# Node numbering of a four-layer graph network kernel: node n in partition n/25, tile n mod 25

### What does this kernel compute?

```python
h = relu(layernorm(x)); x = x + L0(h)   # segment_sum(w * (h @ W)[dst], src) + b
h = relu(layernorm(x)); x = x + L1(h)   # two gcn_conv of width 512 between layer norms, plus h @ Ws
h = relu(layernorm(x)); x = x + L2(h)   # two weighted gcn_conv of width 256
h = relu(layernorm(x)); x = x + L3(h)   # edge scores, softmax over src, weighted sum over dst
...
# gcn_conv: dis = rsqrt(degree); out = segment_sum(dis[src] * w * dis[dst] * (x @ W)[src], dst) + b
```

### What does the change do?

The node of partition p in tile t is p * 25 + t, in place of t * 125 + p. The view `(p t) f -> p t f` is used for the load of x, for all tables and for the output; one partition's 25 rows are then one run in DRAM. The slot computation takes local = n / 25 and tile = n mod 25. `layer_norm` stores its table (used for layer 1's alone) with five DMAs of five tiles. For that the layer-1 rows lie packed at the end of acc (`acc1`) and have 258 columns, the last one zero, in place of 257. Scratch tiles of the side work move inside acc. A ScalarE activation of one column is issued before the wait for x, ahead of layer norm 0's loop.

```diff
--- before.py
+++ after.py
@@ -155,7 +155,7 @@
 
 
         table0 = dram("table0", (NODES, D))
-        table1 = dram("table1", (NODES, D + 1))
+        table1 = dram("table1", (NODES, D + 2))
         table2 = dram("table2", (NODES, H))
         table3 = dram("table3", (NODES, D))
         table4 = dram("table4", (NODES, D))
@@ -223,10 +223,12 @@
         arrived = [sem(f"arrived{r}") for r in range(GROUP)]
         passes = [0]
 
+        def by_tile(table):
+
+            return table.rearrange("(p t) f -> p t f", t=TILES)
+
         def node_rows(table, t, lo, hi):
-            if isinstance(t, int):
-                return table[t * P:(t + 1) * P, lo:hi]
-            return table[bass.ds(t * P, P), lo:hi]
+            return at(by_tile(table), t, lo, hi)
 
 
 
@@ -381,10 +383,10 @@
 
                 link(dve, nc.vector.tensor_copy(node_f, nodes_i))
 
-                link(dve, nc.vector.tensor_scalar(tmp, node_f, 1.0 / P, 0.5 / P - 0.5, ALU.mult, ALU.add))
+                link(dve, nc.vector.tensor_scalar(tmp, node_f, 1.0 / TILES, 0.5 / TILES - 0.5, ALU.mult, ALU.add))
                 link(dve, nc.vector.tensor_scalar(tmp, tmp, ROUND, None, ALU.add))
-                link(dve, nc.vector.tensor_scalar(hi, tmp, ROUND, None, ALU.subtract))
-                link(dve, nc.vector.scalar_tensor_tensor(local, hi, -float(P), node_f, ALU.mult, ALU.add))
+                link(dve, nc.vector.tensor_scalar(local, tmp, ROUND, None, ALU.subtract))
+                link(dve, nc.vector.scalar_tensor_tensor(hi, local, -float(TILES), node_f, ALU.mult, ALU.add))
 
                 for b in range(TILES):
                     nc.vector.scalar_tensor_tensor((mask, tmp)[b % 2], hi, float(b), ones_e, ALU.is_equal, ALU.mult,
@@ -541,10 +543,10 @@
                     @block.sync
                     def _(sp):
                         table, buf, w = store
-                        with sp.Fori(0, TILES) as t:
-                            sp.wait_ge(applied, t + 1)
-                            sp.dma_start(node_rows(table, t, 0, w), at(buf, t, 0, w)).then_inc(stored, 16)
-                        sp.wait_ge(stored, 16 * TILES)
+                        for t in range(0, TILES, 5):
+                            sp.wait_ge(applied, t + 5)
+                            sp.dma_start(by_tile(table)[:, t:t + 5, 0:w], buf[0:P, t:t + 5, 0:w]).then_inc(stored, 16)
+                        sp.wait_ge(stored, 16 * (TILES // 5))
 
 
 
@@ -771,6 +773,8 @@
                 act.dma_start(wa_b[:, 0:D], L3_wa.broadcast_to([128, D])).then_inc(loaded_w, 16)
 
 
+                act.wait_ge(const_ready, 5)
+                nc.scalar.activation(ssq[:, 0:1], ones[0:P, 0:1], ACT.Copy)
                 act.wait_ge(loaded_x, 16)
                 with act.Fori(0, TILES) as t:
                     nc.scalar.activation(at(hbuf, t, 0, D), at(x, t, 0, D), ACT.Copy, scale=-1.0 / D, accum_out=col(mean, t))\
@@ -834,7 +838,7 @@
                 sp.dma_start(dst_i, dst_in.rearrange("(p c) -> p c", p=P)).then_inc(loaded_e, 16)
                 sp.dma_start(src_i, src_in.rearrange("(p c) -> p c", p=P)).then_inc(loaded_e, 16)
                 sp.dma_start(wgt, ew_in.rearrange("(p c) -> p c", p=P)).then_inc(loaded_e, 16)
-                sp.dma_start(x[0:P, :, :], x_in.rearrange("(t p) f -> p t f", p=P)).then_inc(loaded_x, 16)
+                sp.dma_start(x[0:P, :, :], by_tile(x_in)).then_inc(loaded_x, 16)
                 for tile, w, k in weights:
                     sp.dma_start(tile[:, :, :], w.rearrange("(k p) n -> p k n", k=k)).then_inc(loaded_w, 16)
                 sp.wait_ge(pad_ready, REC)
@@ -1198,8 +1202,9 @@
             return nc.vector.tensor_tensor(at(x, t, 0, D), o, at(x, t, 0, D), ALU.add)
 
 
-        aside_hot = acc[0:P, 0:8, D + 2:D + 2 + SLOTS]
-        aside_part = acc[0:P, 8:16, D + 2:D + 2 + SLOTS]
+        acc1 = aflat[:, TILES * (H - D - 2):TILES * H].rearrange("p (a b) -> p a b", a=TILES)
+        aside_hot = aflat[0:P, 0:8 * SLOTS].rearrange("p (a b) -> p a b", a=8)
+        aside_part = aflat[0:P, 8 * SLOTS:16 * SLOTS].rearrange("p (a b) -> p a b", a=8)
         aside_chunk = flat[0:P, 6000:6000 + 4 * CHUNKS].rearrange("p (a b) -> p a b", a=4)
 
         def permute(name, values, into):
@@ -1353,11 +1358,12 @@
         with nc.Block() as block:
             @block.vector
             def _(dve):
-                nc.vector.tensor_copy(acc[0:P, :, D], dis1)
+                nc.vector.tensor_copy(acc1[0:P, :, D], dis1)
+                nc.vector.memset(acc1[0:P, :, D + 1:D + 2], 0.0)
                 nc.vector.memset(tile_in[:, :, D + 1:D + 2], 1.0)
-        layer_norm("ln1b", hbuf, acc, D, ACT.Identity, scale=dis1, store=(table1, acc, D + 1))
-        sum_over_edges(table1, D + 1, aside=(skip_path(), weights_d), epilogue=keep_weights)
-        project("l1p", acc, 2, w11, H, None,
+        layer_norm("ln1b", hbuf, acc1, D, ACT.Identity, scale=dis1, store=(table1, acc1, D + 2))
+        sum_over_edges(table1, D + 2, dest=acc1, aside=(skip_path(), weights_d), epilogue=keep_weights)
+        project("l1p", acc1, 2, w11, H, None,
                 lambda t, o: nc.scalar.activation(at(acc, t, 0, H), o, ACT.Gelu), on_scalar=True,
                 aug=b11_r, scale=dis1, store=(table2, acc, H),
                 touch=lambda t: nc.vector.tensor_scalar(at(acc, t, 0, H), at(acc, t, 0, H), col(dis1, t), None, ALU.mult))
@@ -1563,7 +1569,7 @@
         with nc.Block() as block:
             @block.sync
             def _(sp):
-                sp.dma_start(table_src.rearrange("(t p) f -> p t f", p=P)[:, :, 0:WPT], acc[0:P, :, 0:WPT])\
+                sp.dma_start(by_tile(table_src)[:, :, 0:WPT], acc[0:P, :, 0:WPT])\
                     .then_inc(ps_stored, 16)
                 sp.wait_ge(ps_stored, 16)
 
@@ -1835,7 +1841,7 @@
                 run_steps(dve, 8, 6, step)
 
         out_stored = sem("out_stored")
-        out_rows = out.rearrange("(t p) f -> p t f", p=P)
+        out_rows = by_tile(out)
         with nc.Block() as block:
             @block.sync
             def _(sp):
```

### Where does the old version spend its time?

The page is one execution under the profiler, slowest core; times in us unless marked ns, Lnnn a source line. Parts: engine busy times, 40 slices in busy tenths (PEclk is TensorE's granted clock), DMA queues, the critical chain, the costliest instruction groups (busy, mean ns, idle before and its releaser), DMA issues. The chain is left out here.

```text
span 4856.3 us, 84123 instructions
## 1 busy us (share of the span) xinstructions
PE 4307.9 (89%) x14285; PEld 2488.1 (51%) x14286; DVE 3247.0 (67%) x9215; ACT 1572.4 (32%) x5824; POOL 3107.4 (64%) x3148
## 2 busy tenths in 40 slices
PE   1999899957999988888978889898988999889997
PEld 0666555524555422222453333433336888767785
DVE  5676899977888667776345555655554666568885
ACT  5533222232233100000230000100016777667775
POOL 2885677746777447774027777577745777557774
PEclk9999999978999999999985555655569999999998
DMA  2100233323333357774023333333323333267775
GB/s 81 29 2 8 80 103 103 103 70 99 103 103 103 86 158 209 210 210 141 0 63 105 105 105 98 96 105 105 105 75 112 104 104 104 79 171 203 207 206 164
DMA packets 212823, 536.34 MB, mean 110 GB/s; under 512 B 57349, under 2 KB 88287, under 8 KB 212758
## 3 DMA queue, kind: packets, MB, share of 16 engines
q0 software_dynamic: 173600, 492.91, 36.6%
q1 hardware_dynamic: 35338, 41.28, 2.7%
q10 hardware_dynamic: 3820, 1.43, 0.1%
HBM read 501.79 MB, written 33.38 MB: 110 GB/s over the span
## 5 line engine op out<-in xcount | busy, mean ns | idle before, releaser
L898 POOL DMA_INDIRECT G<-table,stage x2080 | 1999.2, 961 | 1146.2 <-issue 631.5
L965 PE MATMUL bank<-G,sel 128*125 128x256 f32 (+2 forms) x4160 | 1925.2, 556 | 211.1 <-DMA G<-table,stage 101.7
L965 PEld LDWEIGHTS bank<-G,sel 128*125 128x125 f32 x4160 | 793.3, 231 | 1450.9 <-DVE sel L912 586.0
L999 DVE TENSOR_TENSOR acc<-bank,acc 125x257 f32 (+2 forms) x1248 | 639.6, 512 | 431.8 <-PE bank L965 390.6
L1219 PE MATMUL bank<-G,acc 125*128 125x416 f32 x1600 | 700.9, 519 | 85.3 <-ACT acc L1255 82.9
L870 ACT ACTIVATE stage<-src_idx 128x4 int32 (+1 forms) x416 | 82.6, 201 | 1502.3 <-PE bank L965 1464.3
L898 POOL DMA_INDIRECT G<-table_src,stage x416 | 405.9, 976 | 198.2 <-issue 106.7
L1255 ACT ACTIVATE acc<-acc,G 125x128 f32<-125x128 f32 x800 | 281.7, 392 | 721.6 <-DVE acc L1229 708.5
L898 POOL DMA_INDIRECT G<-table_pt,stage x416 | 403.2, 969 | 127.8 <-issue 112.4
L1532 DVE SCALAR_TENSOR_TENSOR G<-bank,wa_b 128x258 f32<-128x258 f32 x624 | 264.6, 424 | 193.8 <-PE bank L1516 188.6
L594 POOL DMA_INDIRECT records_s<-acc x225 | 297.1, 1320 | 149.7 <-issue 149.7
(11 more groups left out here) (280 smaller groups left out, 5618.6 us busy)
## 6 DMA issues: line engine op xcount, KB each, us to landing
G<-table,stage POOLq DMA_INDIRECT x2080, 2.8
G<-table_pt,stage POOLq DMA_INDIRECT x416, 2.8
G<-table_src,stage POOLq DMA_INDIRECT x416, 3.8
table<-acc SPq DMA_DIRECT2D x25, 250.0 KB
table<-acc SPq DMA_DIRECT2D x50, 125.0 KB
records_s<-acc POOLq DMA_INDIRECT x225, 2.6
table_pt<-hbuf SPq DMA_DIRECT2D x25, 126.0 KB
table_src<-acc SPq DMA_DIRECT2D x1, 3149.4 KB
```

The source lines that it names most:

```text
L898: pool.indirect_dma_start(gathered(width, r), None, table, bass.IndirectOffsetOnAxis(ap=stage[:, r:r + 1], axis=0))\
L965: nc.tensor.matmul(bank[r % NPS][0:P, 0:width], sel[:, r % NSEL, :], gathered(width, r), start=True, stop=True).then_inc(summed, 1)
L999: nc.vector.tensor_tensor(row, summed_in, row, ALU.add).then_inc(added, 1)
```

### What were the times without the change?

| | before |
|---|---|
| median of 3 runs | 4861.27 us (4860.89 to 4862.28) |
| the profiled execution, its time | 4858.02 us |
| its span | 4856.3 us |
| TensorE / VectorE / ScalarE / GpSimd busy | 89% / 67% / 32% / 64% |
| mean DMA rate over the span | 110 GB/s |
| first transpose of a weight block on TensorE | 53.62 us |
| first store of layer 1's table issued | 1081.35 us |
| last x rows final, end of the span | about 4823, 4856.3 us |

### What happened to the run time?

Change in run time: -0.74%.

The changed kernel takes 4826.0 us (median of 4 runs, 4816.87 to 4830.77) against 4861.8 us before (4860.89 to 4863.31). The ratio is 0.9926, with a 95% interval of 0.9914 to 0.9937: 36 us less. Measured again, on one chip beside 13 runs of the kernel before, the same kernel took 4819.9 us against 4858.6 us, ratio 0.9919 (0.9903 to 0.9936): 39 us less. The profiled execution took 4816.87 us with a span of 4815.1 us; that of before took 4858.02 us with a span of 4856.3 us. The 41.2 us between these two spans can be followed through the traces.

The account below looks back on a forecast made before the run. The prediction took ScalarE to be on the setup's path, holding VectorE, and expected no change in the edge sums. Setup 40, layer 1's table 5 and output 5 sum to 50 us: from 4861.3 to 4811 us, range 4778 to 4830.

Parts of the forecast that it names:

- The prediction's term for it: Setup, layer norm 0's means: one early load hidden under the wait for x replaces 25 table loads, about 31 us less.
- The setup as a whole: Setup, up to where VectorE is freed: fewer table loads and earlier x together save 40 us; TensorE's work behind moves forward.
- The two terms behind the 40: Setup: about 31 us from replacing the table loads and 9 us from x landing earlier.
- an earlier start: Setup: x lands an estimated 5 to 15 us earlier, then the weights limit, so 9 us are counted.
- Layer 1's store: Hand-over of layer 1's table: 5 KB runs in place of 1 KB mean fewer packets, 5 us counted.
- The output store: Store of the output at the end: 5 KB runs in place of 1 KB mean fewer packets, 5 us counted.
- the same few engines with longer runs: Layer 1's table store and output store: the same few engines carry the longer runs, each place gains 2 to 5 us.
- all engines: Layer 1's table store and output store: longer runs spread over all engines, each place gains 12 to 18 us.
- The way to the other side: Per-tile table stores and gathers: rows 25.6 KB apart cost 4% in five passes, 110 us, about 4920 us; slower 0.04.

### Why was the prediction right, and where its terms were not?

**The main cause is the table load in layer norm 0's loop, and it was forecast so.** ScalarE loaded its function table before each of 25 tiles, 1283 ns each and 32.1 us in all, on the path that holds VectorE in the setup. One activation ahead of the loop takes the 25 loads down to one. Added alone to the kernel before, it took 32.1 us off (4826.5 us for 4858.6 us, ratio 0.9934, 0.9917 to 0.9950). The prediction's term for it was 31 us, and so the mechanism was right and its size nearly so. The Trainium skill, "ScalarE: Activation LUTs", section "What ACT_TABLE_LOAD costs", gives about 1283 ns for the load, and the trace agrees with that number; it adds a drain of about 1380 ns to each switch to another set, and these reloads do not show it: a tile took 1.82 us with the load and 0.40 to 0.47 us without, 1.35 to 1.42 us less. The load for the square root later in the setup shows none either: the instruction ahead of it ends at 89.80 us and the one behind it starts at 91.11 us.

**The setup as a whole: 40 us were forecast, 37.5 us came.** The two terms behind the 40 missed in opposite directions, so their sum was closer than either. The loop shortened by 34.3 us (45.9 to 11.6), where 31 us were counted: without the loads between them the tiles also overlap (the second starts at 38.49 us, the first one's accumulator is read until 38.59). For an earlier start the prediction counted 9 us, from an estimate that x would land 5 to 15 us earlier and that the weights would be the next limit; the first tile started 2.8 us earlier. With the new numbering and no early load x released ScalarE at 36.96 us for 40.89 us, 3.9 us earlier. Runs of 25.6 KB in place of 1 KB did not bring more engines: between 15 and 30 us the load moved 133 to 140 GB/s at a share of 0.31 to 0.34, before 118 to 121 GB/s at 0.34. In the changed kernel ScalarE was also busy issuing its own small loads until 36.7 us (9.8 before), so that its one table load was not hidden. The weights did not hold it: the first conversion of a weight block follows the last tile at 63.49 us without a wait.

**Layer 1's store: 5 us were forecast, none came.** From ScalarE's first tile to the first gather the stretch went from 35.4 to 36.6 us. The prediction reasoned from fewer packets and left out that five tiles have to be ready before the first store, which starts 2.6 us after ScalarE's first tile in place of 0.8. The rate in the middle rose from 104 to 122 GB/s, which for 3.2 MB is about 4 us, but the last 9 us moved 45 GB/s. In finer slices the tail is 4.4 us at 18 to 29 GB/s; its 0.11 MB would take 0.9 us at 122 GB/s, so it costs about 3.5 us by this estimate. Later start and tail together cost more than the rate brought. The tail's rate is about that of one engine, if a share of 0.32 of 16 is taken as five engines (122 / 5 = 24); that one of them lags is not shown, and the cause of the tail stays open.

**The output store: 5 us were forecast, 5.1 us came** (27.6 us for 32.7). The prediction held two cases apart: the same few engines with longer runs, 2 to 5 us, or all engines, 12 to 18 us. The first is what happened, since the layout leaves 125 partitions in every DMA. The prediction named both cases and no condition that decides between them; it is the number of partitions. With each output store cut into 112 and 13 partitions the share of the DMA engines in the middle of the store went from 0.32 to 1.03 and the kernel from 4819.9 to 4806.3 us, 13.6 us less.

**The way to the other side did not come about.** The prediction priced at 110 us the case that rows of a tile, now 25.6 KB apart in memory, slow the per-tile stores and the gathers. Between the setup and the output the starts of the stages kept their lead of 36 to 39 us, and the new numbering without the early load gained 6.0 us (4852.7 us for 4858.6 us). A loss of a few us is not excluded. From layer 1's first gather to the output's first store the four traces with the new numbering lost 0.5, 1.4, 1.9 and 5.2 us against the kernel before, and the one with the early load alone 0.2. Runs of one kernel differ by more than that (4852.3 to 4864.2 us for the kernel before), so the loss is not shown either.

**The sum.** 40 + 5 + 5 = 50 us were forecast, 4811 us. Measured were 36 us at first (4826.0 us, 4816.9 to 4830.8) and 39 us when measured again; the profiled execution, the fastest of its four, shows 37.5 - 1.3 + 5.1 = 41.3 us. The gain falls short of the 50 us by 11 to 14 us: 2.5 us are the setup's, 6.3 us layer 1's store, and 2 to 5 us remain. The second profiled execution of the changed kernel, 38.8 us shorter than the one before, shows where such a rest can lie: its setup gained 37.5 us, layer 1's store lost 1.2, the output store gained 5.0, and the stretches between lost 2.5 us. What cost them that was not tried.

### What carries over to other kernels?

Look in the instruction groups for a table load whose count equals the trips of a loop; one activation of the same function ahead of the loop took 25 of them down to one here, and it is worth their full time where the loop is on the path. When a load or store runs at a DMA share well under one, compare that share with the number of partitions before making the runs longer: with 125 partitions the share stayed at 0.31 to 0.34 whether a run had 1 KB or 5 KB, and 112 + 13 partitions nearly doubled the output store's rate (115 to 221 GB/s). Batching stores that follow a producer delays the first one by the batch: from 0.8 to 2.6 us behind the first tile with five tiles of 0.5 us.

### What did the runs show of the hardware?

Two numbers were not expected. In the changed kernel, with x in long runs ahead of the weights, ScalarE's issue of its fifth small column load took 26.88 us (before 0.94 us), at the same time as one weight load's issue on the sync engine took 27.91 us; before the change only the sync engine was held, for 29.27 us. What holds ScalarE there was not tried. And runs of 5 KB in place of 1 KB, at the same share of a third, raised the rate of a store by less than a fifth: from 104 to 122 GB/s for layer 1's table, where the number of DMAs changed too, and from 98 to 116 GB/s over the whole stretch of the output store, which has five DMAs of the same bytes before and after.
